# Masks of a streamed adjacency made by GpSimd instead of VectorE, in a fused graph and expert layer

## The diff under test

The masks of the 16 chunks are made by GpSimd. In its order of work, the mask of chunk k-1 stands behind the deviations of chunk k; the last mask stands behind those of the last chunk. GpSimd's low part of the experts' biases also waits for the masks ahead of it. VectorE's order is otherwise as it was.

```diff
@@ gpsimd, b_low
                 pool.wait_ge(dev0_step, DEV_STEPS * (B_LOW_AT + 1))
+                pool.wait_ge(mask_ready, B_LOW_AT)
@@ gpsimd
+            def masks(k):
+                pool.wait_ge(adj_landed[k], 16)
+                if steps_over(k):
+                    pool.wait_ge(step_done, steps_over(k))
+                nc.gpsimd.tensor_scalar(mask[:, place(k)], arrived(k), 0.0, None, ALU.is_gt).then_inc(mask_ready, 1)
+
             for k in range(CHUNKS):
                 deviations(k)
+                if k > 0:
+                    masks(k - 1)
                 if k == 4:
...
                 if k == B_LOW_AT:
                     b_low()
+            masks(CHUNKS - 1)
             for g in BATCHES[0]:
                 pool.wait_ge(bounded, g + 1)
@@ vector
-            def masks(k):
-                dve.wait_ge(adj_landed[k], 16)
-                if steps_over(k):
-                    dve.wait_ge(step_done, steps_over(k))
-                nc.vector.tensor_scalar(mask[:, place(k)], arrived(k), 0.0, None, ALU.is_gt).then_inc(mask_ready, 1)
-
@@ vector
             statistics_x(0)
             for k in range(CHUNKS):
-                masks(k)
                 low(k)
```

## The program it belongs to

```python
def _L0_gnn_ref(cur, incidence_m):          # 4096x256, 4096x4096
    mask = incidence_m > 0
    head = mask.astype(incidence_m.dtype)
    head = head / jnp.maximum(jnp.sqrt(jnp.sum(head * head, axis=-1, keepdims=True)), 1e-12)
    inc = incidence_m + head
    return (inc @ cur) / jnp.sum(inc, axis=-1, keepdims=True)
...
x = x + _L0_gnn_ref(_layernorm(x), adj)
x = x + _L0_ffn_ref(_layernorm(x)[None], ...)[0]     # 8 experts of 256x256, gated per row
```

## Where the time went without the edit

| | us |
|---|---|
| median of 3 runs (lowest to highest) | 123.0 (121.01 to 123.5) |
| the profiled execution's own time | 121.96 |
| its span on the slowest core (core 5) | 120.4 |
| spans of the other cores | 116.6 to 119.2 |
| TensorE busy | 107.9 (90%) |
| VectorE busy | 91.2 (76%) |
| ScalarE busy | 59.9 (50%) |
| GpSimd busy | 45.0 (37%) |

### One profiled run, no edit

One profiled execution on the slowest core, in us unless ns is written; L12 is line 12 of the kernel. 1 busy time (PEld: TensorE's weight loads), 2 busy tenths in 40 slices (PEclk: granted clock), 3 DMA queues, 4 the chain that ended last, 5 costly groups with the idle time before them and its releaser, 6 DMA issues.

```text
span 120.4 us, 2578 instructions; the slowest of 8 cores (116.6 to 120.4 us)
## 1 busy us (share of the span) xinstructions
PE 107.9 (90%) x771; PEld 96.5 (80%) x771; DVE 91.2 (76%) x174; ACT 59.9 (50%) x107; POOL 45.0 (37%) x93
## 2 busy tenths in 40 slices
PE   3997999979499999899985999999999999995980
PEld 1344999969499999899975999999978878883870
DVE  1456878637993677999999998699846288889782
ACT  4239557789992999956828636250120703100000
POOL 5273784640586136588757200335422000000000
PEclk9999999999999999999997699999999999999998
DMA  2999999999689997672000040000000000000301
GB/s 75 215 261 236 286 280 326 333 322 351 175 295 356 311 324 255 184 255 78 0 0 5 3 163 11 0 5 0 0 0 0 3 0 8 0 0 22 109 0 44
DMA packets 6957, 15.93 MB, mean 132 GB/s; under 512 B 1160, under 2 KB 1696, under 8 KB 6944
## 3 DMA queue, kind: packets, MB, share of 16 engines
q1 hardware_dynamic: 6944, 15.77, 42.2%
HBM read 15.24 MB, written 0.52 MB: 131 GB/s over the span
## 4 chain that ended last, share of the span: by engine, by line
DVE 22%; DMA 22%; PE 22%; issue 16%; ACT 5%; SPq 5%; POOL 3%; DVEq 1%; ACTq 0%; POOLq 0%
DMA adj_in<-adj_shared 18%; PE bank L894 10%; DVE x L725 6%; DMA x_in<-x_all 4%; DVE scratch L570 3%; SPq L306 3%; DVE xn_lo L531 3%; PE bank L822 2%; ACT adj_hi L427 2%; PE bank L826 2%; PE bank L824 2%; PE bank L827 2%; PE bank L823 2%; DVE stats L527 2%; ACT x_in L434 2%
## 5 line engine op out<-in xcount | busy, mean ns | idle before, releaser
L822 PE MATMUL bank<-xn_hi,adj_hi 128*128 128x258 f32 x128 | 37.2, 291 | 5.0 <-DVE xn_lo L531 5.0
L824 PE MATMUL bank<-xn_hi,adj_lo 128*128 128x258 f32 x128 | 36.5, 285 | 0.0
L823 PE MATMUL bank<-xn_lo,adj_hi 128*128 128x256 f32 x128 | 36.3, 284 | 0.0
L822 PEld LDWEIGHTS bank<-xn_hi,adj_hi 128*128 128x128 f32 x128 | 24.6, 192 | 6.3 <-issue 6.0
L826 PE MATMUL bank<-xn_hi,mask 128*128 128x258 f32 x96 | 27.6, 287 | 0.0
L827 PE MATMUL bank<-xn_lo,mask 128*128 128x256 f32 x96 | 27.4, 286 | 0.0
L824 PEld LDWEIGHTS bank<-xn_hi,adj_lo 128*128 128x128 f32 x128 | 24.6, 192 | 0.0
L823 PEld LDWEIGHTS bank<-xn_lo,adj_hi 128*128 128x128 f32 x128 | 24.6, 192 | 0.0
L434 ACT ACTIVATE x_in<-x_in,shift,rstd 128x256 f32<-128x256 f32 x32 | 18.1, 618 | 8.0 <-POOL shift L381 8.0
L827 PEld LDWEIGHTS bank<-xn_lo,mask 128*128 128x128 f32 x96 | 18.7, 194 | 0.0
L826 PEld LDWEIGHTS bank<-xn_hi,mask 128*128 128x128 f32 x96 | 18.5, 193 | 0.0
(11 more groups left out here) (88 smaller groups left out, 136.5 us busy)
## 6 DMA issues: line engine op xcount, KB each, us to landing
adj_in<-adj_shared SPq DMA_DIRECT2D x16, 384.0 KB, 9.2
x_in<-x_all SPq DMA_DIRECT2D x16, 256.0 KB, 8.7
adj_tile<-adj_joined SPq DMA_DIRECT2D x4, 512.0 KB, 11.6
w_in<-w_exp SPq DMA_DIRECT2D x4, 512.0 KB, 7.3
x<-x_own SPq DMA_DIRECT2D x1, 512.0 KB, 9.2
out<-x SPq DMA_DIRECT2D x4, 128.0 KB, 1.8
work<-b_exp SPq DMA_DIRECT2D x3, 8.0 KB
gate_raw<-gate SPq DMA_DIRECT2D x1, 9.0 KB, 10.6
```

What stands on the lines that cost most here:

```text
L822: nc.tensor.matmul(agg[g][:, 0:DX], a_hi, x_hi, start=start, stop=False)
L823: nc.tensor.matmul(agg[g][:, 0:D], a_hi, x_lo, start=False, stop=False)
L824: mm = nc.tensor.matmul(agg[g][:, 0:DX], a_lo, x_hi, start=False, stop=stop)
```

## Timing with the edit

The kernel now needs 18.5% more time.

| | before | after |
|---|---|---|
| median, us (lowest to highest) | 122.46 (121.01 to 123.5) | 144.3 (143.06 to 145.33) |
| span of the profiled core, us | 120.4 | 142.8 |
| VectorE busy, us | 91.2 | 85.6 |
| GpSimd busy, us | 45.0 | 84.5 |

The medians are of four runs each. The changed kernel is slower by a ratio of 1.185, with a 95% interval of 1.167 to 1.202. All cores are late alike: their spans are 140.7 to 142.8 us. Now and then an execution is some per cent slower, with a lower granted clock on the cores of one die, and the ratios leave such executions out.

A forecast was written before the change was run, and what follows sets the result against it. VectorE was taken to set the pace late in the stage. Waits saved (1 to 1.5 us) and clock (up to 1.5 us), less about 0.5 us for later masks, made 123.0 less about 2: 121.2 us, range 118.4 to 125.6 us.

The forecast's parts named there:

- the mask's length: On GpSimd, the 128x768 mask pass of each chunk was estimated at 0.8 to 1.0 us, from a 128x512 memset at 0.53 us.
- GpSimd has the room on average: In the stage of 16 chunks, GpSimd can take the added mask pass on average, with two costs: turn-taking and later masks.
- The strongest way to the other side: Middle chunks: a GpSimd mask of 1.5 us or more makes deviations and mask exceed TensorE's 3.6 us a chunk; 126 us.
- The taking of turns: VectorE and GpSimd seem to alternate, so a 0.9 us mask may hold VectorE; 0.2 to 0.3 us of each 0.5 lost.
- The later masks: Mask k stands behind chunk k+1's deviations (3.0 us), so masks come 2 to 3 us later, giving back about 0.5 us.
- The relief of VectorE: Late in the stage, masks off VectorE save 1 to 1.5 us of TensorE's waits and up to 1.5 us of lowered clock.

## Afterwards

### Why the prediction was wrong

**The main cause.** The change made the kernel 22 us slower (144.3 us for 122.5 us, ratio 1.185), because it filled GpSimd's queue beyond TensorE's pace. A mask of 128x768 takes GpSimd 2.14 us at the median, and with the four small instructions on x's deviations a chunk costs GpSimd 5.1 us, where TensorE multiplies a chunk in 3.6 us. GpSimd was busy about 9.1 of every 10 us in the stage, and TensorE waited 19.1 us for masks, in 10 waits. With GpSimd making the masks a second time for nobody and VectorE's masks kept, the kernel took 139.7 us, beside 121.8 to 124.5 us for the kernel before: the added work alone costs 15 to 18 us, whoever uses its result. With GpSimd making half of each mask, TensorE of the profiled core was busy without a pause from 20 to 60 us, and the kernel took 128.8 us, a time set by one core of 126.6 us, with the other seven at 118.1 to 121.5 us.

**The step that failed: the mask's length.** The prediction took 0.8 to 1.0 us for the mask on GpSimd, from a memset of 128x512 that took 0.53 us. A memset reads nothing and compares nothing. Measured were 2.14 us for 768 columns and 1.18 us for 384, that is 2.5 ns for each column ((2138 - 1178) / 384), where VectorE's 0.55 us for 768 columns comes to 0.7 ns. In the kernel before, GpSimd's small instructions took a mean of 0.55, 0.43, 0.84 and 0.37 us, in all 2.2 us, and the gaps between them some 0.4 us. With 0.9 us more, a chunk would have cost 3.5 us and fitted under 3.6 us; with 2.3 us (the mask's mean) it costs 4.9 to 5.1 us. This one number turned "GpSimd has the room on average" into its opposite. The sum was not made either: the prediction read 3.0 us for one chunk's small instructions, and with 0.9 us for a mask that is 3.9 us, already more than the 3.6 us. In the Trainium skill, "GPSIMD Engine Reference", section 4.1 Engine selection, one-input elementwise work on GpSimd is called roughly line-rate; this comparison of f32 into fp32r was 3.9 times as long as on VectorE (2.14 against 0.55 us), and the measurement decides.

**The strongest way to the other side was the right mechanism, sized too small.** The prediction named a mask of 1.5 us or more, so that deviations and mask exceed 3.6 us a chunk, with 126 us, just outside its own range, which ended at 125.6 us. The mask took 2.14 us, and the excess was 1.5 us a chunk instead of the 0.3 us beyond the gain that it took. That 16 x 1.5 us is 24 us, close to the 22 us measured, is in part chance: with its waits TensorE needed 4.1 us a chunk before (65.2 us for 16) and 5.2 us after (83.5 us).

**The taking of turns was right in kind and laid on the wrong engine.** The prediction took back 0.2 to 0.3 us of every 0.5 us saved on VectorE, for the time that VectorE would wait for GpSimd's mask. VectorE's passes hardly grew: the low part of adj took a mean of 0.995 us for 0.960 us. GpSimd is the one that waits: its four small instructions a chunk came to a mean of some 2.4 us in the changed kernel and to 1.5 us (0.21, 0.25, 0.81 and 0.22 us) in the run whose VectorE had no two-input passes in the stage. That run took 129.3 us, 15 us less than the changed kernel, while the same edit won the kernel before only some 4.7 us. So contention is what lifts GpSimd's chunk from about 4.2 to 5.2 us (mean distance of two masks in the two runs). VectorE's side is not nothing: in the run without two-input passes its low part of adj took a mean of 0.90 us, where the same pass took 0.68 us with no masks on GpSimd. By these numbers neither the mask's length nor the contention alone would have cost 22 us; no run has the one without the other.

**The later masks.** The prediction gave 0.5 us to masks that stand behind the next chunk's deviations. With each mask put ahead of the next deviations the kernel took 141.1 us, 3.2 us less than changed. That is the start, as the 16 chunks themselves took 83.3 us for 83.5 us: the first mask waited for the second chunk's x, so that TensorE began the first chunk at 14.5 us, after a standstill of 4.6 us, and the mean granted clock between 10 and 20 us was 0.66, a mixture of the two levels (1.2 and 2.4 GHz). The rest is not a matter of order.

**The relief of VectorE.** The prediction put 1 to 1.5 us of waits and up to 1.5 us of clock on it. With the masks left out but for 2 of 768 columns the kernel took 121.55 us for 122.96 us (ratio 0.991, 0.986 to 0.996), so some 1.2 us, less than half of what was taken. VectorE was rid of 6.3 of its 8.9 us of masks, but TensorE's waits for the low part of x stayed at 5.2 us. Even a mask that cost GpSimd nothing would hardly have brought 2%. The sum also slips a little: 123.0 less about 2 is 121.0 and not 121.2 us, on which nothing hangs.

**What adds up, and what stays open.** The spans of the profiled cores differ by 22.4 us (142.8 for 120.4 us). By place, the matmuls with the mask begin 4.0 us later (15.3 for 11.3 us) and their stage is 18.3 us longer. By TensorE's account, 16.0 us more are standing still (28.5 for 12.5 us), and 6.4 us more are busy time for the same 771 matmuls (114.3 for 107.9 us), at a mean granted clock of 0.940 for 0.982. By cause, 15 to 18 us come with the added GpSimd work alone and about 3 with the order at the start, and 1 to 4 us were not taken apart. In the run with the masks made twice, one wait of 6.2 us is for the fourth group's inverse norm, a single small GpSimd instruction that stood behind a mask. How the 15 to 18 us divide between the mask's own length and the contention is estimated only, as each makes the other worse.

### What to carry to other kernels

Before work is moved to an engine that is idle on average, add up its queue for one turn of the loop, with the moved instruction at its length on that engine, and compare that with the pace of the engine that bounds the loop: here 2.6 us had 1.0 us to spare, and 2.3 us were added. A memset is no price for an instruction that reads and compares; where no row has the price, the range must reach as far as the loop would be slowed if it is two or three times the guess. And a relief is worth what its engine's wait ends last for, not its busy time: 6.3 us of VectorE's work taken away brought about 1.2 us.

### What the runs showed of the hardware

A small GpSimd instruction that starts under certain VectorE passes ends only when the pass does. Products of two elements took 0.20 us alone and 0.95 us beside one pass with two SBUF inputs, and one took 4.75 us beside six VectorE passes run back to back; each ended within 0.1 us of the pass that it overlapped or at the end of the row of passes. VectorE's mask, a pass with one input, did the same in the kernel before: on its eight cores 63 of the 70 instructions of 0.19 us that started under it, with time left to end there, were held to its end. Of 38 that started so under VectorE's statistics of x or its scaling of the fourth group's mask none was held. VectorE's mask and GpSimd's rstd, 0.19 us when alone, in the timelines of the kernel before:

```profile
34.03 0.55 DVE L538 TENSOR_SCALAR mask<-adj_in 128x768 fp32r<-128x768 f32 x1
```

```profile
34.26 0.38 POOL L376 TENSOR_SCALAR rstd<-stats 128x2 f32<-128x2 f32 x1
```

The reverse was rare in the changed kernel, and shorter than the GpSimd instruction: passes of 0.95 and 1.22 us took 1.58 and 1.83 us while GpSimd made two masks in a row. In the changed kernel's timeline of VectorE:

```profile
87.86 1.58 DVE L548 TENSOR_TENSOR adj_lo<-adj_in,adj_hi 128x768 fp32r<-128x768 f32 x1
...
89.98 1.83 DVE L548 TENSOR_TENSOR adj_lo<-adj_tile,adj_hi 128x1024 fp32r<-128x1024 f32 x1
```

and GpSimd in the same stretch, its two masks in one line (the second starts at 89.91 us and takes 2.12 us):

```profile
86.83 5.20 POOL L406 TENSOR_SCALAR mask<-adj_in 128x768 fp32r<-128x768 f32 x2
```

In the Trainium skill, "SBUF — State Buffer", section SBUF: two separate sides, the port pair that VectorE and GpSimd share is an exclusive lock, held for a whole instruction by whichever comes first; on VectorE's side it is taken by passes with two SBUF inputs, against a GpSimd instruction that reads SBUF, and by passes in a two-port mode. The traces agree where VectorE comes first, with the 0.95 and 4.75 us of GpSimd's waits. They differ where GpSimd comes first: the pass at 89.98 us started behind the mask at 89.91 us and ended before it (91.81 and 92.03 us), some 0.6 us longer than alone, where a lock for the whole instruction would have held it past 92.03 us. The measurement decides, with the reserve that the spans of GpSimd in a profile are rough. That GpSimd gets no turn between passes that follow each other without a gap is what the 4.75 us show here.
